# First FFN and attention in one block, norms of the FFN on GpSimd, tokens routed in one go

## What was changed

- The first FFN and attention become one block. In the first FFN two MLP chunks instead of one come behind the experts (`LATE = (2, 1)`). Beside the last of them attention's first steps are run: adding the experts' rows, norm, transposes, features and values of its first chunk, and the norm of the second. Attention's first arrays share memory with the FFN's through another order of allocation.
- The norms of both FFNs are made three to a chunk beside chunks 0 to 2, instead of two to a chunk beside 0 to 3. DVE takes the statistics; GpSimd scales to y and updates x. ACT writes each transposed chunk once instead of twice.
- The tokens are routed all at once behind chunk 2 instead of in two halves.

```diff
-FIRST = NC - 1
-LAST = FIRST + NE
-PARTS = ((0, NT // 2), (NT // 2, NT))
+LATE = (2, 1)
+LAST = NC + NE - 1
+def first_ffn_and_attention(nc, mem, ffn_args, attention_args):
...
+            @block.vector
+            def _(dve):
+                beside, rest = attention.vector(dve)
+                ffn.vector(dve, beside)
+                rest()
...
 # GpSimd, FFN
-                nc.gpsimd.tensor_copy(y_all[:, bass.ds(a * TT, TT), 0:D], y[:]).then_inc(s["y_kept"], 1)
+                for t in range(TT):
+                    i = nc.gpsimd.tensor_scalar(y_all[:, a * TT + t, 0:D], x_all[:, a * TT + t, :], mean[:, t:t + 1],
+                                                r[:, 1, t:t + 1], ALU.subtract, ALU.mult)
+                i.then_inc(s["y_ready"], 1)
+            nc.gpsimd.tensor_scalar(lin[:, 0, :], r[:, 0, :], 0.5, 1.0, ALU.mult, ALU.add)
+            nc.gpsimd.tensor_tensor(lin[:, 1, :], mean, r[:, 0, :], ALU.mult).then_inc(s["lin_ready"], 1)
+            pool.wait_ge(s["lin_ready"], a * 2 + 1)
+            nc.gpsimd.tensor_scalar(lin[:, 1, :], lin[:, 1, :], -0.5, None, ALU.mult).then_inc(s["lin_ready"], 1)
+            pool.wait_ge(s["lin_ready"], a * 2 + 2)
+            for t in range(TT):
+                i = nc.gpsimd.tensor_scalar(x_all[:, a * TT + t, :], x_all[:, a * TT + t, :], lin[:, 0, t:t + 1],
+                                            lin[:, 1, t:t + 1], ALU.mult, ALU.add)
+            i.then_inc(s["x_made"], 1)
...
 # PE, norms beside chunk c
-                p, a, b = c * 2, c * 2 + 1, c * 2 + 2
-                at = {EARLY: lambda: route(p), 2: lambda: turn(a), 4: lambda: route(a)}
-                    at[6] = lambda: turn(b)
+            a, b, d = c * 3 + 1, c * 3 + 2, c * 3 + 3
+            at = {EARLY: lambda: route(d - 3), 2: lambda: turn(a), 3: lambda: route(a)}
+            if b < NC:
+                at.update({4: lambda: turn(b), 5: lambda: route(b), 7: lambda: turn(d)})
...
 # DVE, FFN
-            mlp(1, False, also(norms(1), {7: [lambda: choose(0)]}))
-            mlp(2, False, also(norms(2), {1: [lambda: place(0)], 3: [lambda: address(0)], 5: [lambda: weigh(0)]}))
-            mlp(3, False, also(norms(3), {7: [lambda: choose(1)]}))
-            mlp(4, False, {0: [lambda: mix_of(NC - 1), lambda: place(1)], 1: [lambda: address(1)], 2: [lambda: weigh(1)]})
-            mlp(5)
+        mlp(1, norms(1))
+        mlp(2, also(norms(2), {6: [choose]}))
+        mlp(3, {0: [place], 1: [address], 2: [weigh]})
+        for c in range(4, first_late - 1):
+            mlp(c)
...
-            mlp_last()
+        for c in range(first_late, NC - 1):
+            mlp(c, (beside or {}).get(c), c + NE)
+        mlp_last((beside or {}).get(NC - 1, {}))
...
 # PE, attention
+        beside_last = {EARLY: lambda: turn_early(0), 0: lambda: project_features(0), 1: lambda: project_values(0, 0),
+                       3: lambda: project_values(0, 1), 5: lambda: turn_early(1), 7: lambda: project_features(1)}
+        def rest():
+            project_values(1, 0)
+            project_values(1, 1)
+            pe.wait_ge(ffn.mlp.gelu_done, (LAST + 1) * NK)
+            pe.wait_ge(ffn.mlp.evacuated, LAST + 2)
             scores(0, 0)
...
 # DVE, attention
+        beside_before = {6: [begin(combine, 0), begin(stats_, 0), begin(norm, 0)]}
+        beside_last = {0: [begin(combine, 1)], 1: [begin(stats_, 1)], 2: [begin(early_read, 0), begin(norm, 1)],
+                       3: [begin(mono_of, 0)], 4: [begin(high_of, 0), begin(low_of, 0)], 5: [begin(queries_of, 0)],
+                       6: [begin(combine, 2)], 7: [begin(stats_, 2)]}
```

More of the change, by code:

```diff
@@ L15 @@
 from contextlib import ExitStack
+from collections import namedtuple
 from math import sqrt
@@ L103, in macaron, with _ @@
         constants(nc, mem, wg, res_coef, nw, nb, inter_b, res_inter_b, res_inter_w, x_tiles, x_in, w1_in)
[L104 to L108, removed]
+        ffn_args = (x_tiles, x_in, res_inter_w, res_output_w, res_output_b, inter_w, output_w, output_b, slots_in,
+                    moe_rows, out, w1_in)
+        first_ffn_and_attention(nc, mem, ffn_args, (Wp, bp, Wv, Wo, moe_rows))
+        with ExitStack() as ctx:
+            ffn = ffn_programs(nc, ctx, ctx, mem, 1, *ffn_args)
+            block = ctx.enter_context(nc.Block())
+            block.sync(ffn.sync)
+            block.gpsimd(ffn.gpsimd)
+            block.vector(ffn.vector)
+            block.scalar(ffn.scalar)
+            block.tensor(ffn.tensor)
+def first_ffn_and_attention(nc, mem, ffn_args, attention_args):
+    with ExitStack() as sems:
+        with ExitStack() as ctx:
+            ffn = ffn_programs(nc, ctx, sems, mem, 0, *ffn_args)
+        with ExitStack() as ctx:
+            attention = attention_programs(nc, ctx, sems, mem, ffn, *attention_args)
+            block = ctx.enter_context(nc.Block())
+            @block.sync
+            def _(sp):
+                ffn.sync(sp)
+                attention.sync(sp)
+            @block.gpsimd
+            def _(pool):
+                ffn.gpsimd(pool)
+                attention.gpsimd(pool)
+            @block.vector
[3 more added lines that the diff above has]
+                rest()
+            @block.scalar
+            def _(act):
+                beside, rest = attention.scalar(act)
+                ffn.scalar(act, beside)
+                rest()
+            @block.tensor
+            def _(pe):
+                beside, rest = attention.tensor(pe)
+                ffn.tensor(pe, beside)
+                rest()
 def load_x(nc, mem, sp, x_tiles, x_in, c):
@@ new lines, in ffn_programs @@
+    raw1 = flat[:, 0:KD * INTER].rearrange("p (k n) -> p k n", k=KD)
+    raw2 = flat[:, KD * INTER:KD * INTER + NK * D].rearrange("p (k n) -> p k n", k=NK)
+    with nc.sbuf_tensor(f"{tag}_y_all", [P, NT, ROW], F32) as y_all:
+        pass
+    ew1 = [sb(f"ew1_{n}", [P, W_RING, KD, P], F32R) for n in ("hi", "lo")]
+    ew2 = [sb(f"ew2_{n}", [P, W_RING, D], F32R) for n in ("hi", "lo")]
+    sb("y_all_rest", [P, NT * ROW - 2 * W_RING * (KD * P + D)])
+    aT = sb("aT", [P, KD, CH])
+    zeros = sb("zeros", [P, ROW])
@@ new lines, in gpsimd, with norm, give_back @@
+    def gpsimd(pool):
+        nc.gpsimd.memset(zeros[:], 0.0).then_inc(s["zeros_ready"], 1)
+        nc.gpsimd.tensor_scalar(y_all[:, :, D], mem["spare"][:], 1.0 - TOKENS, None, ALU.add)
+        def norm(a):
+            mean, r = mv[:, a % 2, :, 0], rstd[:, a % 2]
+            rows = slice(a * TT, (a + 1) * TT)
+            if a < NORMED:
+                nc.gpsimd.tensor_copy(y_all[:, rows, 0:D], y[:])
+            else:
+                pool.wait_ge(s["var_ready"], a + 1 - NORMED)
+                nc.gpsimd.tensor_tensor(r.rearrange("p a t -> p (a t)"), var[:, a % 2].rearrange("p a t -> p (a t)"),
+                                        mem["minus_half"][:], ALU.pow).then_inc(s["rstd_ready"], 1)
+                pool.wait_ge(s["rstd_ready"], a + 1 - NORMED)
+                for t in range(TT):
[11 more added lines that the diff above has]
+            i.then_inc(s["x_made"], 1)
+        for a in range(NC):
+            norm(a)
+        pool.wait_ge(s["x_made"], NC)
+        pool.wait_ge(s["scatter_ready"], 1)
+        pool.wait_ge(s["zeroed"], 16 * (TOKENS // CH))
+        for t in range(NT):
+            nc.gpsimd.indirect_dma_start(
+                out=slots_in, out_offset=bass.IndirectOffsetOnAxis(ap=scatter_at[:, t:t + 1], axis=0),
+                in_=y_all[:, t, :], in_offset=None).then_inc(s["scattered"], 16)
+        pool.wait_ge(s["scattered"], 16 * NT)
+        def give_back(e, first=False):
+            if not first:
+                pool.wait_ge(s["idled"], e)
+            pool.wait_ge(s["to_ready"], e + 1)
+            pool.wait_ge(s["done_ready"], e + 1)
+            nc.gpsimd.tensor_tensor(pool_idle[:], mem["minus_half"][:, 0:1], mem["minus_half"][:, 0:1],
+                                    ALU.mult).then_inc(s["idled"], 1)
+            for t in range(TT):
+                nc.gpsimd.indirect_dma_start(
+                    out=to_rows, out_offset=bass.IndirectOffsetOnAxis(ap=to[:, t:t + 1], axis=0),
+                    in_=part[:, t, :], in_offset=None, **how).then_inc(s["stored"], 16)
+        how = dict(compute_op=ALU.add) if last_layer else {}
+        if last_layer:
+            pool.wait_ge(s["x_out"], 16 * (NC + 1))
+        else:
+            pool.wait_ge(s["moe_zeroed"], 16 * (TOKENS // CH))
+        give_back(0, first=True)
+        with pool.Fori(1, NE) as e:
+            give_back(e)
+        pool.wait_ge(s["stored"], 16 * TT * NE)
@@ new lines, in empty_last, with rows_T, mlp @@
+                dve.wait_ge(m.evacuated, LAST + n + 1)
+                for t in range(n * half, (n + 1) * half):
+                    x = y[:, t, :] if last_layer else x_all[:, c * TT + t, :]
+                    i = v.scalar_tensor_tensor(x, part[:, t, :], c0[:, c * TT + t:c * TT + t + 1], x, ALU.mult, ALU.add)
+                i.then_inc(s["updated"], 1)
```

(248 more changed lines are left out.)

1584 lines of the change are left out of this document (636 added, 948 removed).

## What the kernel has to compute

```python
x = x + 0.5 * ffn(layernorm(x), ...)
x = x + attention(layernorm(x), Wp, bp, Wv, Wo)
x = x + 0.5 * ffn(layernorm(x), ...)          # the same weights again

def ffn(x):                                   # 8 experts, top 1, 512 slots each
    a = layer_norm(x)
    gates = softmax(a @ wg)                   # one expert per token, dropped when its slots are full
    moe = combine(expert_mlp(dispatch(a)))    # 256 -> 1024 -> gelu -> 256 for each expert
    res = gelu(a @ res_w1 + b1) @ res_w2 + b2 # an MLP of the same size over all tokens
    c = softmax(a @ res_coef)
    return res * c[:, :1] + moe * c[:, 1:] + x

def attention(x):                             # 8 heads of 32, causal
    p = sigmoid(x @ Wp + bp)                  # 5 numbers a head
    sim = cumprod(p_q * p_k + (1 - p_q) * (1 - p_k)).sum() / 5
    return (softmax(causal(sim)) @ (x @ Wv)) @ Wo
```

## Baseline

| what | us |
|---|---|
| time, median of 3 runs (1284.67 to 1286.14) | 1285.98 |
| the profiled execution: its own time, its span | 1286.66, 1284.7 |
| PE busy, share of the span | 1209.0, 94% |
| DVE busy | 920.8, 72% |
| ACT busy | 715.6, 56% |
| GpSimd (POOL) busy | 232.8, 18% |

### One profiled run, no edit

One profiled execution on the slowest core, in us unless ns is written; L12 is line 12 of the kernel. 1 busy time (PEld: TensorE's weight loads), 2 busy tenths in 40 slices (PEclk: granted clock), 3 DMA queues, 4 the chain that ended last, 5 costly groups with the idle time before them and its releaser, 6 DMA issues. The chain is left out here.

```text
span 1284.7 us, 28658 instructions
## 1 busy us (share of the span) xinstructions
PE 1209.0 (94%) x11177; PEld 905.5 (70%) x11177; DVE 920.8 (72%) x2075; ACT 715.6 (56%) x1038; POOL 232.8 (18%) x225
## 2 busy tenths in 40 slices
PE   5999998999999479999999999988999998999998
PEld 4989887999999334443444443437999897999987
DVE  5886646888883657787785958576786548878874
ACT  4565544455454146777776768765565544554553
POOL 2226400121121000000110000012225500322422
PEclk9999999999999779999999999998999999999999
DMA  9603112444320283140322404007102513664622
GB/s 271 194 1 132 58 34 70 132 151 155 111 94 18 84 149 52 18 84 19 54 58 42 68 2 67 2 2 186 34 22 79 189 34 115 147 147 116 150 54 50
DMA packets 144993, 110.59 MB, mean 86 GB/s; under 512 B 73132, under 2 KB 132856, under 8 KB 144888
## 3 DMA queue, kind: packets, MB, share of 16 engines
q1 hardware_dynamic: 135672, 92.27, 27.8%
q0 software_dynamic: 9216, 16.85, 5.8%
HBM read 57.59 MB, written 34.73 MB: 72 GB/s over the span
## 5 line engine op out<-in xcount | busy, mean ns | idle before, releaser
L248 ACT ACTIVATE f_h<-f_up,vecT 128x512 f32<-128x512 f32 x256 | 176.5, 690 | 357.1 <-PE f_up L237 353.0
L1398 ACT ACTIVATE a_probs<-a_S 128x1024 f32<-128x1024 f32 (+3 forms) x320 | 272.6, 899 | 72.9 <-PE a_S L1300 37.8
L258 DVE TENSOR_TENSOR f_h_lo<-f_h,f_h_hi 128x512 fp32r<-128x512 f32 x256 | 176.3, 690 | 142.8 <-ACT f_h_hi L248 138.9
L1296 PE MATMUL a_S<-a_QT,a_KT 128*32 128x512 f16 (+3 forms) x2560 | 172.6, 352 | 13.1 <-DMA a_QT<-a_Qf 7.8
L248 ACT ACTIVATE f_h_hi<-f_up,vecT 128x512 fp32r<-128x512 f32 x256 | 174.7, 682 | 0.0
L1296 PEld LDWEIGHTS a_S<-a_QT,a_KT 128*32 128x32 f16 x2560 | 59.0, 96 | 144.4 <-ACT a_probs L1398 77.1
L1571 DVE TENSOR_TENSOR a_probs<-a_probs 128x2048 f32<-128x2048 f32 (+1 forms) x60 | 131.0, 2184 | 39.5 <-ACT a_probs L1398 39.0
L269 PE MATMUL f_down<-f_w_hi,f_h_hi 128*128 128x256 f32 x512 | 146.1, 285 | 1.4 <-DVE f_h_lo L258 1.2
L1317 PE MATMUL a_cx<-a_probs,a_V 128*32 128x512 f32 (+3 forms) x1280 | 145.3, 530 | 0.6 <-ACT a_probs L1398 0.6
L271 PE MATMUL f_down<-f_w_hi,f_h_lo 128*128 128x256 f32 x512 | 145.4, 284 | 0.0
L270 PE MATMUL f_down<-f_w_lo,f_h_hi 128*128 128x256 f32 x512 | 145.4, 284 | 0.0
(11 more groups left out here) (185 smaller groups left out, 2155.3 us busy)
## 6 DMA issues: line engine op xcount, KB each, us to landing
f_aT_all<-in_L_ffn_inter_w SPq DMA_DIRECT2D x32, 512.0 KB, 4.1
f_aT_all<-in_L_ffn_output_w SPq DMA_DIRECT2D x32, 512.0 KB, 5.1
slots_in<-f_zeros SPq DMA_DIRECT2D x16, 516.0 KB, 13.3
f_aT_all<-slots_in SPq DMA_DIRECT2D x16, 516.0 KB, 4.3
out<-x_all SPq DMA_DIRECT2D x9, 512.0 KB, 4.0
x_all<-in_L_attn_x SPq DMA_DIRECT2D x8, 512.0 KB, 9.0
moe_rows<-f_zeros SPq DMA_DIRECT2D x8, 512.0 KB, 8.6
a_moe<-moe_rows SPq DMA_DIRECT2D x6, 512.0 KB, 4.0
```

The lines of the kernel that those rows point to most:

```text
L248: i = self.nc.scalar.activation(to, self.up_ps[k % UP_BANKS][:], ACT.Gelu_apprx_tanh, bias=bias)
L258: nc.vector.tensor_tensor(lo, h, hi, ALU.subtract).then_inc(self.h_split, 1)
L1296: last = nc.tensor.matmul(S[hp][k:k + DH, i, lo:CH], KT[:, h, j * P + k:j * P + k + DH], QT[:, c % 2, h, lo:CH], start=True, stop=not diag)
L1398: nc.scalar.activation(probs[:, q % P_RING, hp * 2:hp * 2 + 2, lo:CH], S[hp][:, :, lo:CH], ACT.Exp).then_inc(exp_done[hp], 1)
```

## On the chip

Change in run time: +0.43%.

| what | before | after |
|---|---|---|
| time, median of 8 runs each, us | 1285.63 | 1291.03 |
| ratio after to before, 95% interval | | 1.0043, 1.0032 to 1.0054 |
| span of the profiled execution, us | 1284.7 | 1289.7 |
| PE / DVE / ACT / POOL busy, us | 1209.0 / 920.8 / 715.6 / 232.8 | 1208.6 / 865.8 / 687.6 / 341.2 |
| PE idle (span less busy), us | 75.7 | 81.1 |

A forecast was written before the change was run, and what follows sets the result against it. PE was taken to bound the kernel nearly everywhere, so the change pays where PE stands still: 1286 - 30 + 2 + 3 + 1 = 1262 us, less about 1 us of clock, gives 1261 us, between 1250 and 1272.

The forecast's parts named there:

- the overlap: From the last MLP chunk to the first attention scores: work carried inside that chunk turns 43.3 us into 13, 30 us saved.
- y at 1.8 us for a norm: FFN norms on GpSimd: scaling to y estimated at 1.8 us a norm; DVE did a chunk's y in 1.38 us.
- norms and start: FFN norms on GpSimd: 3 us for waits of the transposes over both layers, and 1 us at the start.
- x with multiply and add: FFN norms on GpSimd: the x step estimated at 1.8 us a norm, like y.
- power: FFN norms on GpSimd: the power step costs 1.84 us.
- the small steps with their latencies: FFN norms on GpSimd: three small steps at 1 us, with latencies of 1.5 us.
- Three forecast norms: FFN chunks with three norms on GpSimd: 8 us a norm, 24 us for three, close to a chunk.
- The way named for a slower time: GpSimd's scaling at several times the copy's cost: 17 us norms, six chunks and the scatter wait, 1292 us; slower 0.04.
- two times 3.95 us: Last MLP chunk: projections PE carries inside it, part of about 11 us with transposes and the features' short matmuls.
- DVE's hold on h_lo: Last MLP chunk: some 15 us of extra DVE work may hold back h_lo, charged at 2 us.
- Routing in one train: Routing all tokens at once: 32 scatters in about 41 us, still ending before the experts, so costing nothing.
- the clock: PE's granted clock no longer has to recover: about 1 us less.

## Afterwards

### Why the prediction was right about the overlap and wrong about the time

**The main cause.** GpSimd scales y, the rows of the FFN's norm, with subtract and multiply, and one 128x256 of that takes it 1323 ns, four of them in a norm. A norm holds GpSimd for 9.5 to 10.9 us instead of the 8 us that were forecast, and three of them for 31.1 us. With 4.7 to 6.3 us of waiting for the next statistics, chunks 0 and 1 of an FFN take 34.8 to 37.4 us, where PE has 30.5 us of work, or less. That, with a start later by 2.15 us, costs 28.2 us over both FFNs, and it eats the 27.6 us that the overlap of the first FFN's end with attention wins. With y alone given back to DVE the kernel took 1261.07 us, and with y still on GpSimd but computed with multiply and add (614 ns) 1262.86 us, against 1291.03 us for the changed kernel and about 1286 us before.

**Step that failed.** The prediction put y at 1.8 us for a norm, beside a copy of 1024 columns at 1.23 us, and charged 4 us for norms and start. It is 5.3 us for a norm (four times 1323 ns), and norms and start cost 28.2 us. For the other scaling of the same norm, x with multiply and add, forecast at 1.8 us too, the guess was closer: 582 ns, 2.3 us for a norm. The trace of before held no two-step operation of that size on GpSimd, so the price was a guess, and it was given a weight that only a measured price deserves. The other terms of the norm offset a part: power took 2.1 us where 1.84 was forecast, but the small steps with their latencies 0.8 us where 2.5 was. And one term was left out: the time between the last norm of a chunk and the first of the next, in which GpSimd waits for DVE's statistics (4.7 to 6.3 us). The prediction compared three norms with a chunk and set this wait at nothing.

**A small error in price made a large one in time.** Three forecast norms were 24 us, which the prediction itself called close to a chunk. With multiply and add GpSimd was busy for 24.00 us in chunk 1, and the chunk took PE's 30.48 us. With subtract and multiply it was busy for 31.05 us, and the chunk took 37.38 us: 7.05 us more of GpSimd's work made the chunk 6.90 us longer. With y on DVE GpSimd was busy for 17.84 us, and the chunk took 30.48 us all the same. So up to about 24 us GpSimd's work cost nothing, and of the 7 us above that nearly all was paid. The way named for a slower time (norms of 17 us, waits of 5 us and more in six chunks, 1292 us) had the right mechanism but asked for too bad a norm: 9.5 to 10.9 us were enough. That its 1292 us lie within 1 us of the measured time is luck, since neither its norm nor its six chunks came: the long chunks were four, 0 and 1 of each FFN.

**The overlap was forecast well.** Forecast: 43.3 us between the last matmul and the first scores become 13, 30 us saved. Measured: from the last MLP chunk's first gelu to the first scores 64.67 us before, 34.99 after, 29.7 us less; 27.6 us of it are left at the second FFN. With attention's early steps run behind the chunk instead of beside it the kernel took 1308.59 us, 17.6 us more. One reading under this term was wrong: the projections of two chunks were counted as two times 3.95 us, but the row of 3.95 us, read from the trace of before, is half a chunk. They took 13.2 us before and take 11.5 us now, so that PE carries some 13.6 us with the transposes and not 11.

**DVE's hold on h_lo was under-charged.** PE needs h_lo, the low part of the gelu's output, from DVE before it can project down. Forecast was a delay of 2 us, in the last chunk. It came in the chunk before: adding, statistics, the wait for the power and scaling stand as one piece of DVE ahead of an h_lo, and the chunk takes 27.79 us instead of 22.82, that is 5 us. Of these 3.3 us are PE's wait. The rest is slower matmuls: for 2.73 us behind the pause the granted clock was 0.50, the lower of its two levels (1.2 GHz), where it had been 1.00 (2.4 GHz) in the 19.9 us ahead of the pause, with PE busy all the time.

**Routing in one train cost nothing,** as forecast: PE waits 7.0 us for the experts' rows, 7.1 before. Nor did three norms to a chunk by themselves: with y on DVE the first five chunks took 137.47 us, 137.14 before.

**The sum.** The forecast was 1286 us, less 30 for the overlap, plus 2 for h_lo, plus 4 for the norms and the start, less 1 for the clock: 1261 us. With the norms' 28.2 us in place of 4, 5 us in place of 2, and 27.6 us in place of 30, it becomes 1290.6 us; measured were 1291.03. That the kernels with y cheap took 1261 and 1263 us, the very time forecast, is in part luck. With y on DVE the overlap gave 27.5 us where 30 was forecast, and the late chunks lost 5.1 where 2 was; norms and start made up for it, which took 1.5 us less than before instead of 4 more. With multiply and add the three were 29.9, 5.0 and 0.9 us.

### What to carry to other kernels

Before work is moved to an idle engine, add up what it will carry in one period of the pipeline, with the waits that its own order forces on it, and compare that with the period: idle 82% of the span says nothing if three norms of some 10 us and a wait of 5 us stand in a chunk of 30. A price taken from another operation is a guess (here 1.8 us, after a copy, for what took 5.3), and where the sum is near the period the result depends on that price more than on all others. If an engine turns out as the pace, look at its costliest operation first: here another form of the same arithmetic was worth 28.2 us, nearly as much as moving it back (30.0).

### What the runs showed of the hardware

- GpSimd's two-step scaling of 128x256 f32 with per-partition scalars took 1281 to 1325 ns on average with subtract and multiply, and 559 to 641 ns with multiply and add, over the changed kernel and the five others. Neither the stride of the mean (1281 ns when packed) nor the destination's rows of 258 (614 ns with multiply and add) explains it. Whether it is the subtraction, or the order of the two steps, was not tried. The Trainium skill, GPSIMD Engine Reference, Engine selection, calls one-input elementwise work on GpSimd "roughly line-rate". A copy of 128x1024 in 1037 to 1236 ns fits that, being about as fast as DVE's addition of that size (1.22 us); subtract and multiply takes about as long for a quarter of the columns, and multiply and add half as long, and here the measurement decides.
- The granted clock fell behind PE's pauses, but not every time. After a single pause of 3.3 us it was 0.50 for 2.73 us. In chunk 1 of the first FFN, in which PE stood still for 4.6 of 37.38 us in short waits, it was 0.95 (a mean over the two levels), and the same 217 matmul records were busy for 32.77 us instead of the 30.48 us that they took at 1.00 without the waits. In chunk 1 of the second FFN, with 4.6 us of such waits in 35.75, it stayed at 1.00, and the records were busy for 31.17 us.
